# A perceiver layer's drain: the last tile's butterflies by halves on VectorE, the third tile's clip on ScalarE, the last copies shared by two engines

## The edit

The butterflies of the last tile run on VectorE alone: the first stage (which crosses the halves) on all 2048 values, the other three stages for each half by itself, the second half behind the third tile's scales. TensorE transposes and transforms the last tile by halves, with the third tile's transposes between them. The third tile's clip moves from VectorE to ScalarE, as Relu(limit - x), and the copy behind its transposes turns it back. The last tile's magnitudes are reduced in three parts; one small operation of the scales is merged into another for all tiles. The second half of the last tile's rounding and of its last copy go to VectorE, and its clips come ahead of the third tile's residual add. PSUM banks of the last two tiles change with it.

```diff
--- before.py
+++ after.py
@@ -125,11 +125,13 @@
         thr = sb("thr", [P, 2, 3], fp32)
         epsc = sb("epsc", [P, 1], fp32)
         rndc = sb("rndc", [P, 1], fp32)
+        clipc = sb("clipc", [P, 1], fp32)
+        topc = sb("topc", [P, 1], fp32)
         fbs = sb("fbs", [P, 1], fp32)
         amax = sb("amax", [P, T4], fp32)
         qsc = sb("qsc", [P, T4], fp32)
         rsc = sb("rsc", [P, T4], fp32)
-        zhalf = sb("zhalf", [P, 2], fp32)
+        zpart = sb("zpart", [P, 3], fp32)
         gsc = sb("gsc", [P, T4], fp32)
         zmax = sb("zmax", [P, 4, T4], fp32)
 
@@ -263,6 +265,9 @@
         y_full = sem("y_full")
         bfly_v = sem("bfly_v")
         bfly_p = sem("bfly_p")
+        z_rnd_last = sem("z_rnd_last")
+        zT_last = sem("zT_last")
+        z_part = sem("z_part")
         z_amax = sem("z_amax")
         z_t = sem("z_t")
         z_rnd = sem("z_rnd")
@@ -407,10 +412,10 @@
         VCOLS = 88
 
         def z_bank(t, h):
-            return (4 if t < T4 - 2 else 2) + h
+            return (4 if t < T4 - 2 else 0) + h
 
         def down_bank(t):
-            return 6 if t < T4 - 2 else t % 2
+            return 6 if t < T4 - 2 else t
 
         def bank_b16(n):
             return ps[:, n, :].bitcast(bf16)
@@ -424,7 +429,7 @@
             dst = dst.rearrange("p (a two w n) -> p a two w n", two=2, w=w, n=P)[:, :, :, :, lo:hi]
             if 4 * t + s:
                 eng.wait_ge(done, 2 * (4 * t + s))
-            api = nc.vector if hi < P else nc.gpsimd
+            api = nc.gpsimd if lo else nc.vector
             api.tensor_tensor(dst[:, :, 0, :, :], src[:, :, 0, :, :], src[:, :, 1, :, :], ALU.add).then_inc(done, 1)
             api.tensor_tensor(dst[:, :, 1, :, :], src[:, :, 0, :, :], src[:, :, 1, :, :], ALU.subtract).then_inc(done, 1)
 
@@ -520,7 +525,7 @@
                 nc.gpsimd.tensor_tensor(knT[1][:, c, :], awk_raw[:, c, :], raw(knT[0][:, c, :]), ALU.subtract).then_inc(awk_lo, 1)
 
             inverse_root(pool, 2)
-            for t in range(T4):
+            for t in range(T4 - 1):
                 pool.wait_ge(x_done, 4 * t + 4)
                 for s in range(4):
                     butterfly(pool, t, s, VCOLS, P, bfly_p)
@@ -750,17 +755,20 @@
                                                 start=(c == 0), stop=(c == DC - 1))
                     last.then_inc((g_full, u_full)[f], 1)
 
-            def transpose_sums(t):
-                pe.wait_ge(bfly_v, 8 * t + 8)
-                pe.wait_ge(bfly_p, 8 * t + 8)
-                for j in range(4):
+            def transpose_sums(t, banks=range(4)):
+                if t < T4 - 1:
+                    pe.wait_ge(bfly_p, 8 * t + 8)
+                    pe.wait_ge(bfly_v, 8 * t + 8)
+                else:
+                    pe.wait_ge(bfly_v, 8 * t + (8 if banks[-1] < 2 else 14))
+                for j in banks:
                     pe.wait_ge(x_done, min(4 * T4, 4 * t + 7 + j // 2))
                     for i in range(4 * j, 4 * j + 4):
                         last = nc.tensor.transpose(ps[:, j, i % 4 * P:(i % 4 + 1) * P], X[t % 2][:, i * P:(i + 1) * P], ident)
                     last.then_inc(xt_full, 1)
 
-            def transform(t):
-                for j in range(4):
+            def transform(t, banks=range(4)):
+                for j in banks:
                     pe.wait_ge(xt_done, 4 * t + j + 1)
                     if t:
                         pe.wait_ge(z_rnd, 2 * t - 1 + j // 2)
@@ -769,23 +777,28 @@
                     for i in range(4 * j, 4 * j + 4):
                         last = nc.tensor.matmul(ps[:, 4 + j, i % 4 * P:(i % 4 + 1) * P], XT[:, i, :], hada,
                                                 start=True, stop=True)
-                    if j % 2:
-                        last.then_inc(y_full, 1)
+                    last.then_inc(y_full, 1)
 
             def transpose_z(t, h):
                 pe.wait_ge(z_ready, 2 * t + h + 1)
-                if t >= T4 - 2:
-                    pe.wait_ge(xt_done, 4 * T4)
+                if t == T4 - 2:
+                    pe.wait_ge(xt_done, 4 * (T4 - 1) + h + 1)
+                if t == T4 - 1:
+                    pe.wait_ge(zT_done, 2 * (T4 - 2) + h + 1)
                 for i in range(8 * h, 8 * h + 8):
                     last = nc.tensor.transpose(bank_b16(z_bank(t, h))[:, i % 8 * P:(i % 8 + 1) * P], zq[:, i * P:(i + 1) * P], identb[:, :])
                 last.then_inc(zT_full, 1)
 
             def down_product(t):
                 for i in range(FC):
-                    if i % 8 == 0:
+                    if i == 8 and t == T4 - 1:
+                        pe.wait_ge(zT_last, 1)
+                    elif i % 8 == 0:
                         pe.wait_ge(zT_done, 2 * t + i // 8 + 1)
                     if i == 0:
                         pe.wait_ge(z_ready, 2 * t + 2)
+                        if t >= T4 - 2:
+                            pe.wait_ge(xt_done, 4 * T4)
                     last = nc.tensor.matmul(ps[:, down_bank(t), :], zT[:, i, :], down(i), start=(i == 0), stop=(i == FC - 1))
                 last.then_inc(dn_full, 1)
 
@@ -798,26 +811,24 @@
                 gates(0, q)
             transpose_tokens(2)
             transpose_tokens(3)
-            for t in range(T4):
-                if t + 1 < T4:
-                    for q in range(3):
-                        gates(t + 1, q)
-                else:
-                    transpose_sums(t)
-                if t and t + 1 < T4:
+            for t in range(T4 - 1):
+                for q in range(3):
+                    gates(t + 1, q)
+                if t:
                     transpose_z(t - 1, 0)
                     transpose_z(t - 1, 1)
-                if t + 1 < T4:
-                    gates(t + 1, 3)
-                    if t:
-                        down_product(t - 1)
-                    transpose_sums(t)
-                    transform(t)
-                else:
-                    transform(t)
-                    for h in range(2):
-                        transpose_z(t - 1, h)
+                gates(t + 1, 3)
+                if t:
                     down_product(t - 1)
+                transpose_sums(t)
+                transform(t)
+            transpose_sums(T4 - 1, (0, 1))
+            transform(T4 - 1, (0, 1))
+            transpose_sums(T4 - 1, (2, 3))
+            for h in range(2):
+                transpose_z(T4 - 2, h)
+            transform(T4 - 1, (2, 3))
+            down_product(T4 - 2)
             stay_warm(7, down_bank(T4 - 1))
             for h in range(2):
                 transpose_z(T4 - 1, h)
@@ -1046,22 +1057,30 @@
                 for j in banks:
                     act.wait_ge(xt_full, 4 * t + j + 1)
                     if j == 0 and t:
-                        act.wait_ge(y_full, 2 * t)
+                        act.wait_ge(y_full, 4 * t)
                     nc.scalar.copy(XT[:, 4 * j:4 * j + 4, :].rearrange("p i n -> p (i n)"), ps[:, j, :]).then_inc(xt_done, 1)
 
             def scale_round(t, h):
-                act.wait_ge(z_amax, 6 * t + 6)
+                act.wait_ge(z_amax, 4 * t + 4)
                 if t:
                     act.wait_ge(z_ready, 2 * t)
                 cols = slice(h * FF // 2, (h + 1) * FF // 2)
                 nc.scalar.activation(zr[:, cols], Z[:, cols], ACT.Identity, scale=zmax[:, 2, t:t + 1], bias=rndc[:, 0:1])\
                     .then_inc(z_rnd, 1)
 
+            def clip(t, h):
+                act.wait_ge(z_rnd, 2 * t + h + 1)
+                act.wait_ge(zT_full, 2 * t)
+                cols = slice(h * FF // 2, (h + 1) * FF // 2)
+                nc.scalar.activation(zq[:, cols], zr[:, cols], ACT.Relu, scale=-1.0, bias=clipc[:, 0:1]).then_inc(z_ready, 1)
+
             def z_out(t, h):
                 act.wait_ge(zT_full, 2 * t + h + 1)
                 if t:
                     act.wait_ge(dn_full, t)
-                nc.scalar.copy(zT[:, 8 * h:8 * h + 8, :].rearrange("p i n -> p (i n)"), bank_b16(z_bank(t, h))).then_inc(zT_done, 1)
+                clipped = dict(scale=-1.0, bias=topc[:, 0:1]) if t == T4 - 2 else {}
+                nc.scalar.activation(zT[:, 8 * h:8 * h + 8, :].rearrange("p i n -> p (i n)"), bank_b16(z_bank(t, h)), ACT.Identity,
+                                     **clipped).then_inc(zT_done, 1)
 
             def tokens_round(t):
                 act.wait_ge(q_rec, t + 1)
@@ -1079,29 +1098,28 @@
                     tokens_round(q + 1)
             tokens_out(2)
             tokens_out(3)
-            for t in range(T4):
-                if t + 1 < T4:
-                    gate_silu(t + 1, 0)
-                else:
-                    transform_in(t, (0, 1))
+            for t in range(T4 - 1):
+                gate_silu(t + 1, 0)
                 if t:
                     scale_round(t - 1, 0)
                     scale_round(t - 1, 1)
-                if t + 1 == T4:
-                    transform_in(t, (2, 3))
-                if t + 1 < T4:
```

(116 more changed lines are left out.)

## The program it belongs to

```python
def act_quant(x, bits=8):
    qb = float(2 ** (bits - 1))
    scale = qb / jnp.clip(jnp.max(jnp.abs(x), axis=-1, keepdims=True), EPS)
    return jnp.clip(jnp.round(x * scale), -qb, qb - 1) / scale

def fwht(x):                       # over the last dimension, n = 2048
    h = 1
    while h < n:
        x = x.reshape(-1, n // (2 * h), 2, h)
        a, b = (x[..., 0, :], x[..., 1, :])
        x = jnp.stack([a + b, a - b], axis=-2).reshape(-1, n)
        h *= 2
    return x * (1.0 / np.sqrt(n))

gate = bitlinear(x, w_gate)        # act_quant(x) by ternary weights
up = bitlinear(x, w_up)
return einsum(act_quant(fwht(silu(gate) * up)), weight_quant(w_down))
```

## The kernel as it stood

| what | us |
|---|---|
| median of 3 runs (lowest, highest) | 458.77 (458.47, 459.27) |
| the profiled execution's own time | 459.74 |
| its span | 457.9 |
| TensorE busy (granted clock, mean 0.966) | 416.8 |
| VectorE, ScalarE, GpSimd busy | 338.1, 223.5, 82.9 |
| last tile's butterflies on VectorE | 422.28 to 433.47 |
| third tile's transposes and transform on TensorE | 424.74 to 430.42 |
| last residual add on VectorE starts | 454.71 |

### Its profile

One profiled execution on the slowest core, in us unless ns is written; L12 is line 12 of the kernel. 1 busy time (PEld: TensorE's weight loads), 2 busy tenths in 40 slices (PEclk: granted clock), 3 DMA queues, 4 the chain that ended last, 5 costly groups with the idle time before them and its releaser, 6 DMA issues.

```text
span 457.9 us, 5819 instructions
## 1 busy us (share of the span) xinstructions
PE 416.8 (91%) x2288; PEld 328.1 (72%) x2288; DVE 338.1 (74%) x469; ACT 223.5 (49%) x335; POOL 82.9 (18%) x66
## 2 busy tenths in 40 slices
PE   5999999989989999989999999999957695999696
PEld 4888988867778888877888878878635442665573
DVE  5424599969978879659998682237987879999952
ACT  2557433357756455668675602335551352445162
POOL 2640000000000000001700523000000119863900
PEclk9799999999999999999999999999987979999889
DMA  7955057766554777537554200000000000000001
GB/s 222 417 234 183 2 183 276 275 213 247 183 185 156 269 280 298 198 119 303 220 186 177 92 1 0 1 0 1 3 0 1 0 1 0 1 11 16 23 2 46
DMA packets 9243, 57.52 MB, mean 126 GB/s; under 512 B 1024, under 2 KB 1280, under 8 KB 2688
## 3 DMA queue, kind: packets, MB, share of 16 engines
q1 hardware_dynamic: 8064, 48.76, 28.8%
q10 hardware_dynamic: 1152, 8.39, 4.7%
HBM read 56.10 MB, written 1.05 MB: 125 GB/s over the span
## 4 chain that ended last, share of the span: by engine, by line
PE 68%; DVE 23%; ACT 4%; issue 3%; DMA 1%; SPq 0%; POOL 0%; DVEq 0%; ACTq 0%
PE ps L553 20%; PE ps L576 16%; PE ps L327 14%; DVE wst L429 4%; PE ps L563 3%; DVE wst L1285 3%; DVE wst L428 2%; PE ps L599 2%; PE ps L789 2%; DVE asum L1169 2%; PE ps L770 2%; PE ps L749 2%; DVE arena L1127 2%; DMA x_sb<-in_x 1%; PE ps L665 1%
## 5 line engine op out<-in xcount | busy, mean ns | idle before, releaser
L854 ACT CAST arena<-stage 128x1024 fp32r<-128x1024 f32 x64 | 64.2, 1048 | 74.2 <-PE ps L553 47.1
L576 PE MATMUL ps<-arena,pT 128*128 128x512 f32 x408 | 97.5, 394 | 0.4 <-DVE pT L1149 0.4
L553 PE MATMUL ps<-arena 128*128 128x512 f32 (+1 forms) x432 | 93.4, 377 | 0.0
L553 PEld LDWEIGHTS ps<-arena 128*128 128x128 f32 x432 | 77.9, 188 | 15.0
L576 PEld LDWEIGHTS ps<-arena,pT 128*128 128x128 f32 x408 | 75.3, 188 | 15.7 <-DVE pT L1149 0.7
L327 PE MATMUL ps<-arena 128*128 128x512 f32 x288 | 67.2, 393 | 0.0
L327 PEld LDWEIGHTS ps<-arena 128*128 128x128 f32 x288 | 54.5, 190 | 11.2
L352 DVE TENSOR_TENSOR arena<-ps,arena 128x512 fp32r<-128x512 f32 x24 | 16.3, 690 | 47.6 <-ACT arena L346 47.6
L1127 DVE TENSOR_TENSOR arena<-stage,arena 128x1024 fp32r<-128x1024 f32 x32 | 41.0, 1312 | 8.3 <-ACT arena L854 8.3
L513 POOL TENSOR_TENSOR arena<-wo_raw,arena 128x512 fp32r<-128x512 f32 x4 | 9.4, 2386 | 182.7 <-ACT arena L949 182.7
L1119 DVE TENSOR_TENSOR arena<-stage,arena 128x1024 fp32r<-128x1024 f32 x32 | 37.7, 1220 | 3.1 <-ACT arena L854 3.1
(11 more groups left out here) (130 smaller groups left out, 585.8 us busy)
## 6 DMA issues: line engine op xcount, KB each, us to landing
stage<-in_ctxT SPq DMA_DIRECT2D x16, 1024.0 KB, 4.9
stage<-in_ctx SPq DMA_DIRECT2D x16, 1024.0 KB, 4.8
wst<-in_ffn_gate SPq DMA_DIRECT2D x4, 1024.0 KB, 11.0
wst<-in_ffn_up ACTq DMA_DIRECT2D x4, 1024.0 KB, 5.7
wst<-in_ffn_down ACTq DMA_DIRECT2D x4, 1024.0 KB, 5.3
x_sb<-in_x SPq DMA_DIRECT2D x4, 256.0 KB, 3.6
wst<-in_xattn_wq SPq DMA_DIRECT2D x2, 512.0 KB, 7.5
wst<-in_xattn_wk SPq DMA_DIRECT2D x1, 1024.0 KB, 5.0
```

What stands on the lines that cost most here:

```text
L553: last = nc.tensor.matmul(S[s % 2][:, q, 0:n], qT[u][:, c, b * L + q * P:b * L + (q + 1) * P], keys[v][:, c, :], start=(c == 0 and j == 0) ...
L576: last = nc.tensor.matmul(PV[:, q, :], pT[u % 2][m][:, t, q * P:(q + 1) * P], vals, start=(u == 0 and t == 0 and j == 0), stop=(u == CPB a ...
L854: nc.scalar.copy(kv[i % 2][0][:, 2 * s:2 * s + 2, :], KSRC[i % 2][:, 2 * s:2 * s + 2, :]).then_inc(kv_hi, 1)
```

## Timing with the edit

Change in run time: -0.69%.

The changed kernel takes 455.59 us (median, 455.51 to 455.85), the one before 458.74 us (458.47 to 459.27) in the same comparison: a ratio of 0.9931, 95% interval 0.9914 to 0.9948, so 3.15 us less. The profiled execution took 455.63 us with a span of 453.8 us.

A forecast was written before the change was run, and what follows sets the result against it. The prediction took the kernel's end as a serial drain, the gain being how much earlier the third tile's down product ends: 3 us at full clock, 1.8 at half, 2.1 taken. Forecast 456.7 us, range 455.3 to 458.5.

The forecast's parts named there:

- the old wait: Kernel before, last tile: TensorE idles 3.87 us until VectorE and GpSimd finish the butterflies at 433.5.
- the first half's transform at half clock: Last tile: can start at 434.3 after ScalarE's rounding; 2 us at full clock, at half clock lasts until 438.2.
- the third tile's scales were done: VectorE: scales wait for the third tile's transform, done near 433.1; six more half operations end at 436.6.
- The third tile's down product: Ran 444.11 to 447.74 before; how much earlier it ends is the gain: 3 us at full clock, 1.8 at half.
- the steps from there to the down product: Everything behind the half-clock first transform (438.2), if the clock is back by then, ends near 442.3.
- The tail: Behind that down product: seven warm-up matmuls, last tile's transposes and product, the store; about 10.2 us left in place.
- The strongest case against: Broken-up TensorE work keeps the clock at 0.50 until 442; 3 us more stretch, 459.8 us; slower 0.07.
- The prediction's sum: Gain is how much earlier the third tile's down product ends: 1.8 to 3 us, 2.1 us taken.

The follow-up runs named there:

- the kernel with the small parts alone: Kernel before plus only two more constants at the start, the merged operation of the scales, and Identity activation for ScalarE's copy: 458.55 us, ratio 1.0002.

## Afterwards

### Why the prediction was right in direction and range, and 1 us short in size

**The main cause.** The largest part of the 3.15 us comes because the last tile's transform no longer waits for all of its butterflies. In the traces the drain (first butterfly of the last tile to the last residual add) went from 32.43 to 30.28 us. With the butterflies still on VectorE alone but whole, and TensorE's work in one piece, the kernel took 457.32 us against 458.64 us before: 1.3 us of gain are left, so 1.8 of the 3.15 us hang on the halves. Part of what the halves are worth is TensorE's clock. The kernel with whole butterflies ran its transposes at a granted clock of 0.50 (1.2 GHz) and part of its transform too, 3.62 and 5.44 us, with a drain of 33.20 us, in the slowest of its ten executions. With 17 warm-up matmuls in its idle time they took 1.96 and 3.81 us at a granted clock of 1.00 (2.4 GHz), and the drain was 30.57 us, 0.29 us from the full change's. In the timed runs that kernel took 456.20 us, 2.2 us less than before (458.39 us beside it). By these medians 0.9 of the 1.8 us are the clock's and as much the order's, by the ratios to the kernel before 0.6 of 2.0 us; the intervals overlap, so the split isn't settled. Warm-up matmuls alone, in the drain of the kernel before, gained 1.4 us.

**VectorE's chain gets shorter without GpSimd.** The prediction took butterflies of 1.2 us (1024 columns) and 0.6 us (512) alone, against 1.54 us for 704 columns beside GpSimd. Measured were 1.22 and 0.66 us. With warm-up matmuls holding the clock in both, whole butterflies on VectorE alone (with the moved clip and copies) had a drain 1.1 us shorter than the old kernel (30.57 against 31.68 us). Once the work runs by halves less is left of it: with GpSimd's 40 columns of each block given back, the drain was 31.18 instead of 30.28 us and the time 455.97 us. The Trainium skill ("SBUF — State Buffer", Who interferes with whom) says that a VectorE instruction with two SBUF inputs contends with a GpSimd instruction that reads SBUF. This case's traces agree: a half butterfly of 352 columns took 0.82 us beside GpSimd and 0.49 us alone. The prediction also read the old wait as over when both engines finish at 433.5 us: VectorE did, but GpSimd's last butterfly ran until 434.18 us, and TensorE began at 434.28.

**TensorE's clock fell again, as forecast.** The prediction said that TensorE still idles over 2 us and runs the first half's transform at half clock, until 438.2 us. The trace has 2.66 us of idle time, a granted clock of 0.50 from 434 to 436 us, and 3.65 us for matmuls that took 2.00 us in the second half. Moved by the 1.93 us that the drain began later in the trace before, it ended at 438.6. It also started later than forecast, at 435.0 and not at 434.3 us. Behind it is a wait that the prediction left out: the second half of the third tile's transform idled 1.00 us for VectorE's residual add of the second tile, which eight butterfly operations now precede. So the third tile's scales were done 0.5 us later than forecast (431.67 + 1.93 = 433.60 us against 433.1). The Trainium skill ("TensorE: Matmul & The Clock Gate", What's actually happening) says that the throttled clock is the default and activity releases it. The traces here agree: with warm-up matmuls in TensorE's idle time the granted clock stayed at 1.00 from 422 to 448 us in both kernels tried, where without them it fell to 0.50.

**The third tile's down product and the tail.** It was forecast to end 1.8 us earlier with the clock down and 3 us with it up, and 2.1 us was taken. Counted from the drain's start it ended at 25.46 us before (447.74 - 422.28) and at 23.42 us after (443.77 - 420.35), 2.04 us earlier. That the size fits so well is in part luck: the first half's transform ended 0.4 us later than forecast, and the steps from there to the down product took 0.7 us less (3.4 us against 4.1). The tail behind it was forecast to stay at 10.2 us and took 10.0 us (453.8 - 443.77). The strongest case against (a clock at 0.50 until 442 us) didn't come: it was back at 1.00 by 438 us, which is 440 us counted as in the trace before.

**The parts given no gain show none.** The prediction's sum had no term for the clip on ScalarE as a gain or for the shared last copies. With them undone the changed kernel took 455.53 us. The two constants, the merged operation of the scales and the Identity activation, put alone into the old kernel, gave 458.55 us against 458.64.

**The step that failed.** The sum took the drain of one trace for the whole difference. The 2.1 us forecast is the drain's 2.15 us in the traces, but the medians are 3.15 us apart. The late start in the profiled execution of before explains no part of the missing 1 us: its drain began at 422.28 us, that of the seven other traces between 419.88 and 420.61 us, and this makes the traces differ by more than the medians. Against the changed kernel's trace it began 1.93 us late: 1.2 us of it came with a load of x that landed late, some 0.7 us with a granted clock of 0.50 from 12 to 16 us, where the other trace has 1.00. A second trace of the old drain, in the kernel with the small parts alone, came from an execution of 458.08 us. It is 2.45 us slower than the changed kernel's: 2.15 us of drain and 0.26 us of a later start. The other 0.7 us of the 3.15 lie between that execution and the old kernel's median, and no trace shows them.

The record points to the clock for them. Warm-up matmuls in the old kernel's drain saved 1.4 us (ratio 0.9968, 0.9956 to 0.9981), where the drains of the two traces differ by 0.75 us. They also took most of the spread away: ten runs lay between 456.37 and 457.46 us, fifteen without them between 456.31 and 459.65 us. So the half clock seems to cost the old kernel more in some executions than in others. The old kernel's two shortest executions, 455.69 and 455.94 us, had a mean granted clock of 0.974, close to the changed kernel's 0.973, and most others 0.963 to 0.970; but one of 459.50 us had 0.974 too. This stays open, as no trace of one of the old kernel's shorter executions was taken.

### What to carry to other kernels

In a drain, look at what a wait does to TensorE's clock, not only at its length: splitting the last tile so that TensorE gets work sooner and a few idle-time matmuls on a free bank brought nearly the same drain in the traces (30.28 and 30.57 us). Try the matmuls first, as they are the smaller edit: alone they gained 1.4 us in the old kernel. Where two engines slow each other, try one alone on the last tile: here 1024 columns alone took 1.22 us and 704 beside the other engine 1.54 us. When an engine gets more work ahead of a small operation, look for who waits for that operation: the residual add behind the butterflies held TensorE up for 1.00 us. Moving small operations between VectorE and ScalarE gained nothing where they ended ahead of TensorE's queue. And a sum from one trace per kernel can miss part of the difference of the medians: here 1 of 3.15 us.
